# Attention mix on one core: value products in two blocks of 256 queries, and head transpositions with a ring place of their own

## The diff under test

The value products of a step are made in two blocks of 256 queries in place of one of 512, and the order of a step becomes scores 0 and 1, slot 0, products block 0, scores 2 and 3, slot 1, products block 1; in the first step of a unit both blocks are made as one of 512 at the second place. The heads are turned in step 3 instead of step 4, in a ring place that they don't share with the maxima, by four transpositions of 128 columns in place of four float32 matmuls whose moving side is 36 columns of the identity; ScalarE's copy of them then reads 9 of every 32 numbers.

```diff
--- before.py
+++ after.py
@@ -51,7 +51,6 @@
     TWO_ONES = 1.0 + 0x3F80 / 2 ** 23
     KR = 6 * HD
     KX = KR + 2
-    HEADS = ST * J * (HD + 1)
 
     Q_RUNS = [(0, 3, 0), (3, 2, 0), (5, 1, 0)]
     K_RUNS = [(0, 3, 0), (3, 2, 1), (5, 1, 2)]
@@ -229,7 +228,7 @@
         FIRST, LAST = -LEAD, NU * T
         END = LAST + 1
         N_MAX = 2 * LAST
-        K_TURN, K_ACT, K_DVE = 4, 7, 2
+        K_HEADS, K_TURN, K_ACT, K_DVE = 3, 4, 7, 2
 
         def has_max(s):
             return 0 <= s + LEAD < LAST
@@ -275,7 +274,9 @@
                 slot_ring.append(("task", u))
             for j in range(J if has_scores(s) else 0):
                 score_ring.append(("score", J * s + j))
-                if j == 1 and kt == K_TURN:
+                if j == 1 and kt == K_HEADS and turns_heads(u):
+                    score_ring.append(("heads", u))
+                if j == 1 and kt == K_TURN and turns_maxima(u):
                     score_ring.append(("turn", u))
                 if j == 1 and kt == K_ACT and placed(A_ROW, u):
                     score_ring.append(("task", u))
@@ -589,18 +590,19 @@
                                      bias=bias[:, 2:3]).then_inc(ct_evac, 1)
 
             def take_turned(u, src):
-                if turns_maxima(u):
-                    act.wait_ge(maxima_turned, u + 2)
-                    if u >= 1:
-                        act.wait_ge(shift_loaded, 16 * SHIFTS * u)
-                    nc.scalar.activation(shift[:, (u + 1) % 2, :], src[0:32, 256:384],
-                                         ACT.Identity).then_inc(maxima_taken, 1)
-                if turns_heads(u):
-                    if u >= 3:
-                        act.wait_ge(heads_taken, u - 2)
-                    act.wait_ge(heads_turned, u)
-                    nc.scalar.activation(heads_sb[:, (u - 1) % 2, :, :, :].rearrange("p t j c -> p (t j c)"),
-                                         src[:, 0:HEADS], ACT.Identity).then_inc(heads_copied, 1)
+                act.wait_ge(maxima_turned, u + 2)
+                if u >= 1:
+                    act.wait_ge(shift_loaded, 16 * SHIFTS * u)
+                nc.scalar.activation(shift[:, (u + 1) % 2, :], src[0:32, 0:128],
+                                     ACT.Identity).then_inc(maxima_taken, 1)
+
+            def take_heads(u, src):
+                if u >= 3:
+                    act.wait_ge(heads_taken, u - 2)
+                act.wait_ge(heads_turned, u)
+                nc.scalar.activation(heads_sb[:, (u - 1) % 2, :, :, :].rearrange("p t j c -> p (t j) c"),
+                                     src.rearrange("p (n c) -> p n c", c=32)[:, :, 0:HD + 1],
+                                     ACT.Identity).then_inc(heads_copied, 1)
 
             def evacuate(unit):
                 act.wait_ge(pv_done, T * (unit + 1))
@@ -634,7 +636,9 @@
                     act.wait_ge(scores_ready, J * s + j + 1)
                     nc.scalar.activation(p_exp[:, s % 2, j, :], score_bank("score", J * s + j), ACT.Exp,
                                          scale=SCALE).then_inc(exp_done, 1)
-                    if j == 1 and kt == K_TURN:
+                    if j == 1 and kt == K_HEADS and turns_heads(u):
+                        take_heads(u, score_bank("heads", u))
+                    if j == 1 and kt == K_TURN and turns_maxima(u):
                         take_turned(u, score_bank("turn", u))
                     if j == 1 and kt == K_ACT and placed(A_ROW, u):
                         name, part, r = placed(A_ROW, u)
@@ -649,7 +653,7 @@
                         prepare(name, part, u // RU + 1)
 
             evacuate(NU - 1)
-            take_turned(NU, bank(2))
+            take_heads(NU, bank(2))
             o, hg = B - 1, HG - 1
             act.wait_ge(heads_taken, NU)
             act.wait_ge(ctx_gathered, B)
@@ -755,7 +759,7 @@
                         pe.wait_ge(exp_done, n + 1)
                     elif name == "task":
                         taken(*placed(A_ROW, n))
-                    elif turns_heads(n):
+                    elif name == "heads":
                         pe.wait_ge(heads_copied, n)
                     else:
                         pe.wait_ge(maxima_taken, n + 2)
@@ -799,8 +803,13 @@
                                  exp_q[at:at + KX, g % 2, p, half * HQ:(half + 1) * HQ],
                                  start=True, stop=True).then_inc(scores_ready, 1)
 
-            def pv(q):
+            def pv(q, side):
+
+
                 u, t = q // T, q % T
+                if t == 0 and side == 0:
+                    return
+                cols = slice(side * (HQ // 2), (side + 1) * (HQ // 2)) if t else slice(0, HQ)
                 pe.wait_ge(exp_done, J * (q + 1))
                 if t == 0:
                     if u >= 1:
@@ -808,25 +817,25 @@
                     if u % 2 == 0:
                         pe.wait_ge(v_staged, u // 2 + 1)
                 for j in range(J):
-                    last = nc.tensor.matmul(pv_bank[32 * j:32 * j + 32, :], v_now[:, (u // 2) % 2, t, j, :],
-                                            p_exp[:, q % 2, j, :], start=(t == 0), stop=(t == T - 1))
-                last.then_inc(pv_done, 1)
+                    last = nc.tensor.matmul(pv_bank[32 * j:32 * j + 32, cols], v_now[:, (u // 2) % 2, t, j, :],
+                                            p_exp[:, q % 2, j, cols], start=(t == 0),
+                                            stop=(t == T - 1 and side == 1))
+                if side == 1:
+                    last.then_inc(pv_done, 1)
 
             def turn(u, dst):
 
-                if turns_heads(u):
-                    pe.wait_ge(pv_evac, u)
-                    for t in range(ST):
-                        last = nc.tensor.matmul(dst[:, t * J * (HD + 1):(t + 1) * J * (HD + 1)],
-                                                pv_sb[:, (u - 1) % 2, t * 128:(t + 1) * 128],
-                                                ident[:, :].rearrange("p (j c) -> p j c", j=J)[:, :, 0:HD + 1],
-                                                start=True, stop=True)
-                    last.then_inc(heads_turned, 1)
-                if turns_maxima(u):
-                    pe.wait_ge(maxima_split, u + 2)
-                    nc.tensor.transpose(dst[0:32, 256:384],
-                                        max_parts[:, (u + 1) % 2, :, :].rearrange("p c n -> p (c n)"),
-                                        ident[:, :]).then_inc(maxima_turned, 1)
+                pe.wait_ge(maxima_split, u + 2)
+                nc.tensor.transpose(dst[0:32, 0:128], max_parts[:, (u + 1) % 2, :, :].rearrange("p c n -> p (c n)"),
+                                    ident[:, :]).then_inc(maxima_turned, 1)
+
+            def turn_heads(u, dst):
+
+                pe.wait_ge(pv_evac, u)
+                for t in range(ST):
+                    last = nc.tensor.transpose(dst[:, t * 128:(t + 1) * 128],
+                                               pv_sb[:, (u - 1) % 2, t * 128:(t + 1) * 128], ident[:, :])
+                last.then_inc(heads_turned, 1)
 
             pe.wait_ge(w_first, 32)
             for n, name in enumerate(("x", "q", "k", "v")):
@@ -853,28 +862,32 @@
                         prepare(name, part, 0, dst)
                 if s == 0:
                     pe.wait_ge(act_took, ACT_TAKES)
-                if has_scores(s):
-                    scores(s, 0)
-                if has_max(s):
-                    maxima(s, 0)
                 if s == K_TURN - T:
                     taken("memory", 1, 0)
                     turn(-1, bank(0))
                 if has_scores(s):
+                    scores(s, 0)
                     scores(s, 1)
-                    if kt == K_TURN:
+                    if kt == K_HEADS and turns_heads(u):
+                        score_bank_free("heads", u)
+                        turn_heads(u, score_bank("heads", u))
+                    if kt == K_TURN and turns_maxima(u):
                         score_bank_free("turn", u)
                         turn(u, score_bank("turn", u))
                     if kt == K_ACT and placed(A_ROW, u):
                         score_bank_free("task", u)
                         prepare(*placed(A_ROW, u), score_bank("task", u))
                 if has_max(s):
-                    maxima(s, 1)
+                    maxima(s, 0)
+                if has_pv(s):
+                    pv(s - 1, 0)
                 if has_scores(s):
                     scores(s, 2)
                     scores(s, 3)
+                if has_max(s):
+                    maxima(s, 1)
                 if has_pv(s):
-                    pv(s - 1)
+                    pv(s - 1, 1)
                 if kt == K_DVE and placed(D_ROW, u):
                     slot_free("task", u)
                     name, part, r = placed(D_ROW, u)
@@ -886,7 +899,7 @@
                         prepare(name, part, r, dst)
 
             pe.wait_ge(exp_done, LAST * J)
-            turn(NU, bank(2))
```

(1 more changed line is left out.)

## The program it belongs to

```python
def _L0_attn_ref(x, Wq, Wk, Wv, memory, memory_norm, memory_weight):   # 16 heads of 8
    scores = jnp.einsum('bsnd,btnd->bnst', q4, k4) * scale
    probs = jax.nn.softmax(scores, axis=-1)
    a_dot = jnp.einsum('bnst,btnd->bsnd', probs, v4)
    num = sigma_q @ memory
    den = (sigma_q @ memory_norm)[..., None]
    a_mem = (num / den).reshape(B, S, QH, D_HEAD)
    w = jax.nn.sigmoid(memory_weight)
    return (a_dot * (1.0 - w) + a_mem * w).reshape(B, S, D_MODEL)
...
def _L0_ffn_ref(hidden_states, ...):                                    # 16 heads of 8
    gates = jax.nn.softmax(top_vals, axis=-1)
    q = _svd_moe(hidden_states, qWm, qU, qS, qV, qb, top_idx, gates) * SCALE
    k = _svd_moe(hidden_states, kWm, kU, kS, kV, kb, top_idx, gates)
    v = _svd_moe(hidden_states, vWm, vU, vS, vV, vb, top_idx, gates)
    attn = jax.nn.softmax(jnp.einsum('bhsd,bhtd->bhst', q, k), axis=-1)
    ctx = jnp.einsum('bhst,bhtd->bhsd', attn, v)
    return _svd_moe(ctx, oWm, oU, oS, oV, ob, top_idx, gates)
...
x = x + _L0_attn_ref(xn, ...) + _L0_ffn_ref(xn, ...)
```

## Baseline

| | before |
|---|---|
| measured time | 1478.67 us (median; 1470.85 to 1479.54) |
| profiled execution | 1469.93 us, span 1468.1 us |
| TensorE (PE) busy | 1370.2 us, 93% |
| TensorE weight loads (PEld) busy | 369.9 us, 25% |
| VectorE (DVE) busy | 1287.4 us, 88% |
| ScalarE (ACT) busy | 1183.5 us, 81% |
| GpSimd (POOL) busy | 248.2 us, 17% |
| VectorE idle before the row maxima | 110.7 us, 97.2 of it behind the tiles of L783 |
| chain that ended last | PE 71%, DVE 10%, ACT 10%, issue 5% |
| mean granted clock of TensorE | 0.98 |

### One profiled run, no edit

How to read it: one execution, slowest core, us unless ns; L and a number is a source line. 1 busy time by engine, 2 the same in 40 slices (tenths; PEclk the granted TensorE clock), 3 DMA queues, 4 the chain that set the end, 5 groups by cost and what they waited for, 6 DMA issues and landing times.

```text
span 1468.1 us, 25083 instructions
## 1 busy us (share of the span) xinstructions
PE 1370.2 (93%) x9216; PEld 369.9 (25%) x9216; DVE 1287.4 (88%) x1334; ACT 1183.5 (81%) x2347; POOL 248.2 (17%) x428
## 2 busy tenths in 40 slices
PE   2589999999999999999999999999999999999997
PEld 1222222222222222222222222222222222222222
DVE  5889999888999889988989989988898989999970
ACT  3068888888888789888888878888888878888886
POOL 3150021204201002301321102110430100000001
PEclk8589999999999999999999999999999999999999
DMA  5331222322222233122232213232222222232100
GB/s 153 66 88 41 47 57 53 76 55 51 70 55 54 39 66 75 53 48 52 58 76 56 49 43 76 45 66 55 69 60 47 55 50 53 55 55 50 28 2 15
DMA packets 61854, 83.07 MB, mean 57 GB/s; under 512 B 15012, under 2 KB 32932, under 8 KB 61732
## 3 DMA queue, kind: packets, MB, share of 16 engines
q1 hardware_dynamic: 56256, 67.68, 23.2%
q0 software_dynamic: 3792, 12.59, 3.0%
q10 hardware_dynamic: 1684, 1.20, 0.3%
HBM read 66.21 MB, written 14.68 MB: 55 GB/s over the span
## 4 chain that ended last, share of the span: by engine, by line
PE 71%; DVE 10%; ACT 10%; issue 5%; POOL 2%; DMA 1%; ACTq 1%; SPq 0%; POOLq 0%; DVEq 0%
PE psum L811 31%; PE psum L798 21%; PE psum L783 10%; ACT p_exp L635 8%; DVE neg_max L1079 8%; PE psum L820 4%; PE psum L695 2%; ACT pv_sb L607 1%; PE psum L700 1%; PE psum L725 1%; PE psum L745 1%; DMA max_k<-k_parts 1%; PE psum L827 0%; ACTq L534 0%; DMA bias<-in_b_qkv 0%
## 5 line engine op out<-in xcount | busy, mean ns | idle before, releaser
L1079 DVE TENSOR_REDUCE neg_max<-psum 128x1 f32<-128x1024 f32 x1024 | 1212.7, 1218 | 110.7 <-PE psum L783 97.2
L635 ACT ACTIVATE p_exp<-psum 128x512 f32<-128x512 f32 x2048 | 1073.3, 602 | 189.1 <-PE psum L798 182.6
L798 PE MATMUL psum<-exp_q,exp_k 50*128 50x512 bf16 x2048 | 637.0, 382 | 25.6 <-ACT p_exp L635 8.8
L811 PE MATMUL psum<-p_exp,v_now 128*32 128x512 f32 x4096 | 546.5, 606 | 0.1
L783 PE MATMUL psum<-max_k,max_q 48*128 48x512 bf16 x2048 | 480.3, 389 | 39.5 <-DVE neg_max L1079 22.3
L798 PEld LDWEIGHTS psum<-exp_q,exp_k 50*128 50x128 bf16 x2048 | 145.6, 94 | 626.6 <-ACT p_exp L635 516.1
L783 PEld LDWEIGHTS psum<-max_k,max_q 48*128 48x128 bf16 x2048 | 104.6, 94 | 222.9 <-DVE neg_max L1079 157.6
L811 PEld LDWEIGHTS psum<-p_exp,v_now 128*32 128x32 f32 x4096 | 80.9, 108 | 140.3 <-issue 131.9
L491 POOL TENSOR_TENSOR ctx_all<-heads_sb,sum_inv 128x128 f32<-128x128 f32 x64 | 26.0, 406 | 487.8 <-DVE sum_inv L1086 487.8
L480 POOL CAST top<-neg_max 128x16 bf16<-128x16 f32 x64 | 12.6, 197 | 529.9 <-DVE neg_max L1079 529.9
L820 PE MATMUL psum<-ident,pv_sb 128*128 128x36 f32 x512 | 69.2, 282 | 0.8 <-ACT pv_sb L607 0.8
(11 more groups left out here) (103 smaller groups left out, 415.6 us busy)
## 6 DMA issues: line engine op xcount, KB each, us to landing
max_q<-q_parts SPq DMA_DIRECT2D x64, 192.0 KB
max_q<-q_parts SPq DMA_DIRECT2D x64, 128.0 KB
exp_q<-shift SPq DMA_DIRECT2D x512, 1.0 KB
max_k<-k_parts SPq DMA_DIRECT2D x64, 96.0 KB
exp_q<-q_parts SPq DMA_DIRECT2D x64, 96.0 KB
exp_k<-k_parts SPq DMA_DIRECT2D x64, 96.0 KB
max_q<-q_parts SPq DMA_DIRECT2D x64, 64.0 KB
max_k<-k_parts SPq DMA_DIRECT2D x64, 64.0 KB
```

What stands on the lines that cost most here:

```text
L635: nc.scalar.activation(p_exp[:, s % 2, j, :], score_bank("score", J * s + j), ACT.Exp, scale=SCALE).then_inc(exp_done, 1)
L798: nc.tensor.matmul(score_bank("score", n), exp_k[at:at + KX, g % 2, p, kt * 128:(kt + 1) * 128], exp_q[at:at + KX, g % 2, p, half * HQ:(ha ...
L811: last = nc.tensor.matmul(pv_bank[32 * j:32 * j + 32, :], v_now[:, (u // 2) % 2, t, j, :], p_exp[:, q % 2, j, :], start=(t == 0), stop=(t ...
L1079: nc.vector.tensor_reduce(neg_max[:, mu % 2, col:col + 1], max_slot("max", n), AX.X, ALU.max, negate=True).then_inc(ring_free, 1)
```

## Measured

Faster: a run takes 1.2% less time than it did.

The changed kernel takes 1455.35 us (median; 1454.48 to 1456.55) against 1474.76 us of the kernel before in all of its runs so far: a ratio of 0.9884, 95% interval 0.9855 to 0.9914. The profiled executions differ by 1469.93 - 1456.55 = 13.4 us.

What follows compares the result with a forecast made beforehand. A loop through ScalarE bounds the old plain step at 2.45 us; once broken, VectorE bounds it at 2.28. Sum: 1478.7 - 87 - 22 - 5 + 35 = 1400 us, range 1355 to 1448.

Steps and rivals of the forecast that it cites:

- What binds before, and that the loop breaks: Plain step before: score 0, its exponential, score 3 and the products form a 2.45 us loop, which halving the products breaks.
- The price of a block of products of 256 queries: Value products on TensorE: a block costs about 0.57 us, half of 0.85 plus the entry of 0.14 again.
- The other side that was named: Products' weight loads, if unhidden, make a block 0.86 and a step 2.61 us, thus 1561 us; slower by over 1%: 0.06.
- TensorE's sum, 2.02 us a step: TensorE's work in a changed step: 0.88 us for four score and slot pairs plus 1.14 for two product blocks.
- VectorE becomes the bound, at 2.28 us a step: Changed step: VectorE's two maxima, 2.36 us less the overlap, set the pace at about 2.28.
- The saving counted in all 512 steps: Breaking the loop saves 0.17 us in each of 512 steps, 87 us.
- Half of the turn's 0.74 us absorbed, 22 us: Turns split over two steps with slots evenly spaced: about half of their 0.74 us excess is absorbed, 64 x 0.35 us.
- The 35 us taken back: Allowance against the gain, about 0.5 us a unit: tasks, evacuations and reciprocals push VectorE and TensorE onto each other.
- The last steps, without maxima,: The 13 last steps, which have no maxima, save 5 us.

## Review

### Why the prediction was wrong: the gain of a plain step came, but the long steps paid it back

**Main cause of the outcome.** A step of this kernel makes four tiles of scores, numbered 0 to 3 (ScalarE makes exponentials of them), fills two slots for the row maxima (VectorE takes them) and makes the value products; a unit is eight steps, of which some are plain and the others also hold a turn of heads or maxima, a projection or an evacuation. The old order made each plain step of 2.45 us a loop over ScalarE (score 0, its exponential, score 3 in the bank that it frees, the whole block of products), and TensorE idled about half a microsecond inside it. The change broke the loop, and that did save 0.21 us in each plain step. But what is left, 2.24 us, is but for 0.03 us TensorE's own stream without a gap, so work that the old idle time had hidden now costs its full length. The same six repeated matmuls, 0.66 us long, added 0.63 us to a plain step of the changed kernel and 0.17 to one of the kernel before (40 against 15 us in the whole). The same turn of heads and maxima, 1.13 us long, cost 0.75 us over a plain step before and 1.31 us when only the products were changed. So of the 50 us that the four plain steps of each unit gave, 38 were lost in two of the long steps, and the steps with the turns, for which 22 us were counted, gave none.

**What binds before, and that the loop breaks: right, but by little.** The prediction took the loop over ScalarE for the pace of a plain step. The repeated matmuls show it: 0.49 of their 0.66 us ran in the loop's idle time. In the changed kernel the chain of most plain steps has no exponential in it any more, but score 3 still starts only 0.06 us after the exponential of score 0 has ended. In step 0 of a unit, ahead of the evacuation, the chain still runs through ScalarE's four exponentials (2.13 us).

**The price of a block of products of 256 queries: right.** 0.57 us was forecast and measured. The other side that was named, blocks priced by their weight loads at 0.86 us, didn't come.

**TensorE's sum, 2.02 us a step: mis-sized.** It counted four pairs of score and slot matmuls at 0.22 and two blocks. Each half step holds 0.54 for two pairs, not 0.44; it measures 1.11 to 1.14 and a step 2.24. By the trace the 0.1 goes at the change between pairs of bf16 matmuls on half of the array's rows and products in 32 of its columns. The Trainium skill, TensorEngine Tiling (Array Packing), section Key Properties, says that changing the tiling mode drains TensorE. This case agrees as far as it goes: in the trace the products start 0.31 us after the slot's pair, and the pair alone takes 0.22. Before, that change was made twice in a step (into the products and out of them), and now it is made four times. The sum thus left 0.26 us free beside VectorE's 2.28, room that did not exist.

**VectorE becomes the bound, at 2.28 us a step: wrong.** With its reductions halved no step moved, and the kernel gained 7 us, which its trace has ahead of the first score (6.7). With half of the products left out (the undivided blocks excepted) it gained 56, and its plain steps fell to 2.03 to 2.10 us, where ScalarE's exponentials follow each other without a gap. TensorE is the tighter one in the changed kernel. VectorE needs 16 x 1.15 = 18.4 us of a unit of 21.3; two maxima take 2.3 us, more than a plain step of 2.24, and it catches up in the long steps. That the forecast saving of a plain step, 0.17 us, came near the measured 0.21 is luck: it was 2.45 less a bound that isn't one, and TensorE's sum was 0.2 too small.

**The saving counted in all 512 steps: the term that failed most.** The forecast took 0.17 us x 512 = 87 us. Only four of the eight steps of a unit are plain in the changed kernel; these gave 0.80 us a unit, 50 us in 62 units. Step 7, which mostly holds a projection of about 1.1 us, went from 3.13 to 3.49. Step 1 holds the block that was not divided: it went from 2.59 to 2.94, since evacuation (ScalarE's copy of the last unit's products), exponential, score 3 and the whole block of 1.00 us still follow each other there, and slot 1 has come in between. With that block moved ahead of scores 2 and 3, step 1 lost 0.48 us and step 2 gained 0.60, and the kernel ended 9 us slower, as ScalarE then ran out of scores.

**Half of the turn's 0.74 us absorbed, 22 us: wrong.** The prediction had the turn of heads and maxima, split over steps 3 and 4, cost half of what it cost before. Steps 3 and 4 together went from 5.71 to 5.73 us on average. The new form of the heads is itself worth something: four transpositions take 0.66 us (forecast 0.84) where products with the identity took 1.01. With the products changed but the heads left as they were the kernel took 1466.5 us, so the heads' part brings 11 us of the gain and the blocks of products alone 3 us (against 1469.4 us of the kernel before in the same series), a ratio of 0.998. But the gain of the heads' part went into making good what the lost idle time had hidden.

**The 35 us taken back** for collisions of VectorE and TensorE were too little, and the collision was another: work of TensorE and ScalarE in the long steps that no idle time hides any more. Step 1 lost 27 us and step 7 11 us, and the 22 us of the turn didn't come. **The last steps, without maxima,** were to save 5 us; the last two units saved 3.

Part of the excess of steps 3, 4 and 7 is a wait for one of the three PSUM banks that scores and such extra work share, the score ring, and not the work itself. In the medians of the changed kernel the turned heads, the turned maxima and most of the projections start 0.43 to 0.45 us after the step's score 0, which is 0.05 after the exponential of the last step's score 3 has ended and freed their bank (0.38 to 0.40). In the kernel before that exponential ended at 0.10, and the turn started 0.31 us after score 1, which had nothing to wait for. So the wait is about 0.12 us each time, by an estimate from these starts. What stays open is what the kernel would gain without it: a ring of four banks was not tried, and all eight banks are in use.

### What to carry to other kernels

Before counting the saving of a broken wait loop, ask what other work ran in the idle time of that loop, and price it at its full length in the new order; a cheap test is to repeat one known piece of work in a plain step of either kernel and see how much of it is paid. Count a saving only in the steps that have the loop, from the timeline of a whole period: here four of eight. When a stream is cut into more blocks, add the change-over between kinds of matmul once per cut.

### What the runs showed of the hardware that was not expected

In the changed kernel the granted clock of TensorE fell to half (1.2 instead of 2.4 GHz) three times in the middle of the run, for 3.4 us each; in the kernel before it stayed at full speed from about 92 us of the span to its last 8 us. In all of the three places TensorE had just waited for VectorE: it was busy for 1.16 of the 3 us up to 216, for 0.90 of the 2 us up to 562 and for 0.81 of the 2 us up to 909. Busy times of the engines in two stretches of the changed kernel (start:end, length, PE, PEld, DVE, ACT, POOL, granted clock, DMA share, GB/s):

```profile
213.00:216.00 3.00, 1.16 (x8) 0.24 (x6) 3.00 (x4) 3.00 (x8) 2.92 (x2) 1.00 0.63 182
216.00:219.00 3.00, 3.00 (x14) 0.40 (x14) 3.00 (x4) 0.39 (x2) 2.70 (x5) 0.53 0.30 65
```

and of the kernel before in the first of them:

```profile
213.00:216.00 3.00, 2.31 (x20) 0.49 (x19) 3.00 (x4) 2.96 (x7) 3.00 (x2) 1.00 0.59 167
```

TensorE was busy for 1.16 of 3 us ahead of the fall, and for 2.31 in the same stretch before the change, where no fall followed. The wait is for gate computations of one partition that VectorE makes between two maxima, as the chain of the changed kernel shows, and the whole block that came next ran at the low clock, 1.86 us instead of 1.00:

```profile
211.62 1.08 DVE ties L987
212.70 1.13 DVE neg_max L1092
213.83 0.95 DVE ties L989
214.78 1.15 DVE neg_max L1092
215.93 0.05 issue
215.97 0.44 PE psum L787 x2
216.42 1.86 PE psum L820 x8
```

Three such places at some 1.4 us each (in this one 0.86 in the block, and 0.22 + 0.21 + 0.18 in the two pairs and the block behind it) are an estimated 4 us, a small part of what was missing.

The gate computations (`ties` and `above` in the rows, outputs of 64 elements) show one thing more. In both traces each of them takes 0.20 to 0.21 us wherever GpSimd runs nothing beside it, and 0.30 to 1.15 us wherever a GpSimd instruction overlaps it. The four of them in a row took 0.30, 1.15, 1.02 and 1.15 us in each of the three places of the changed kernel, and 0.20, 0.30, 0.77 and 1.02 in the kernel before, where they met GpSimd's work at another moment. That GpSimd is the reason is argued from this pattern; no run moved its work away.
